# DLRM tower on one core: the layer-1 inputs of blocks 6 and 7 turned by VectorE and TensorE in place of a pass through DRAM

## The chip, the cores and the metric

The kernel runs on one core of a Trainium2 chip. The metric is the device time of one execution in microseconds (us), as the median of the runs. One execution of the kernel before was also taken by the hardware profiler; the times of single instructions come from it.

## The reference

For each of 2048 samples, 27 embedding rows of 128 numbers are looked up, the 351 dot products of every two of them are taken, 16 dense features are appended, and three layers follow:

```python
e = jnp.stack([tbl_f[ids[:, f]] for f in range(27)], axis=1)      # (2048, 27, 128)
z = flat(einsum('bnd,bmd->bnm', e, e))[:, pairs i < j]            # (2048, 351)
h = concatenate([z, dense_ctx], axis=1)                           # (2048, 367)
h = maximum(h @ W_top1 + b_top1, 0)                               # 512
h = maximum(h @ W_top2 + b_top2, 0)                               # 256
y = h @ W_top3                                                    # (2048, 1)
```

All is fp32. The kernel keeps that precision by splitting a matrix into a high part (type fp32r) and the rest, so each product of layers 1 and 2 is three matmuls (hi by hi, lo by hi, hi by lo).

## The kernel before

**Tiling.** The samples go in 8 blocks of 256 (`BLOCKS`, `BLK`), each block in 2 tiles of 128 samples (`TILES`). Of the 27 features, 16 are gathered from their tables by GpSimd's indirect DMAs (`GATHERED`, four features to a group, four groups to a tile, a ring of five groups), and 11 are looked up on TensorE as one-hot products (`ONEHOT`): VectorE compares the ids with row numbers (`masks`), TensorE multiplies the masks with the table. ScalarE copies both from PSUM into `emb`, one buffer for even blocks and one for odd.

**Dots.** A block has 8 dots units (`UNITS`), four to a tile. `dot_unit` makes 32 small products of 27 by 27, one for each of 32 samples; ScalarE's `empty_dots` copies a unit from PSUM to `dots`. Units 0 to 3 of a block are its first tile, and unit 4 waits until every group of its second tile is in `emb`.

**The pass through DRAM.** In `dots` the 27 rows i of a sample lie on partitions, four samples at partitions 0, 32, 64, 96, and (j, sample) along the free side. Layer 1 wants the pairs on partitions and samples along the free side. So `dots_store` writes a block to `dots_dram` (four DMAs), and `z_loads` reads it back into `zT` in another order (four DMAs: three chunks of pairs and a remainder, `I_CHUNKS`). `split_z` then makes `z_hi` and `z_lo`. Blocks 0 to 5 do this while later blocks are computed. Block 6's stores and loads run on SP's queue after block 6 ends. Block 7 is cut into its two tiles: the stores are issued by SP and ACT, the loads by POOL and SP, and `split_z_tile` splits each half.

**Order of work.** Every engine's program is written out by hand and runs in order; semaphores join them. TensorE's loop over a block puts, for each unit u, `tile_group` (four transposes of gathered rows), `dot_unit`, one-hot products of the next block, and one quarter of layer 1 (`layer1(b, m)`, 9 matmuls), layer 2 (24) or layer 3 (16 instructions in the trace) of an earlier block. Block 7 has no next block, so its units stand alone: group, unit 0; group, unit 1, layer 2 of block 5; group, unit 2, layer 3 of block 5; group, units 3, 4, 5; two quarters of block 6's layer 1; units 6, 7. After them come the other two quarters, layer 2 of block 6, `last_layer1` (36 matmuls of block 7, the chunk c outside, the quarter m inside), layer 3 of block 6, `last_layer2` and layer 3 of block 7.

The lines below are those that the steps touch: L426 gather, L477 `empty_group`, L496 `empty_dots`, L512 `relu1`, L526 `relu2`, L657 and L660 `split_z`, L672 and L674 `split_z_tile`, L680 `split_h1`, L768 `tile_group`, L784 `dot_unit`, L790 to L792 the three matmuls of a product, L839 `layer3`.

Of the kernel before, what the change touches and what calls it, by code (L numbers as in the profile page):

```python
# [13 lines left out]
P = 128  # L14
# [13 lines left out]
QUAD = 4  # L28
# [98 lines left out]
LATE_LAYER2_AT, LATE_LAYER3_AT = 1, 2  # L127

LATE_LAYER1_AT = 5
# [16 lines left out]
def build(nc, ids_gather, ids_onehot, dense, tables, w1, b1, w2, b2, w3, y):  # L146
# [6 lines left out]
    with ExitStack() as ctx:  # L153
# [87 lines left out]
        last_out = [sem(f"last_out{q}") for q in range(TILES)]  # L241
        z_in = [sem(f"z_in{c}") for c in range(3)]

        late_z_in = [sem(f"late_z_in{c}") for c in range(3)]
        late_dense_in = sem("late_dense_in")
        last_z_in = [sem(f"last_z_in{c}") for c in range(3)]
# [16 lines left out]
        LAST_HALF = FEATURES * NQ // TILES  # L263

        def dots_store(b, at, src, ng, s):


            dst = bass.AP(dots_dram.tensor, b * P * FEATURES * NQ + at + s * ng,
                          [[FEATURES * QUAD * ng, FEATURES], [QUAD * ng, FEATURES], [1, ng]])
            return dst, src[PAD * s:PAD * s + FEATURES, :].rearrange("p (j g) -> p j g", g=ng)  # L270

        def z_loads(b, at, cols, ng):


            row, first = QUAD * ng, b * P * FEATURES * NQ + at
            for c, (a, z) in enumerate(I_CHUNKS):
                yield c, zT[0:(z - a) * KMAX, c, cols], bass.AP(
                    dots_dram.tensor, first + (STRIDE * a + 1) * row,
                    [[row, KMAX], [STRIDE * row, z - a], [1, row]])
            yield 2, zT[FAR_AT:FAR_AT + 13, 2, cols], bass.AP(  # L280
                dots_dram.tensor, first + (KMAX + 1) * row, [[STRIDE * row, 13], [1, row]])

        def z_loads_tile(q):
            return z_loads(LAST, q * P * LAST_HALF, slice(q * P, (q + 1) * P), NQ // TILES)
# [6 lines left out]


# [12 lines left out]
        def _(sp):  # L305
# [40 lines left out]
            def store_dots(b, at, src, ng, landed, samples_of_quad=range(QUAD)):  # L346
                for s in samples_of_quad:
                    sp.dma_start(*dots_store(b, at, src, ng, s)).then_inc(landed, 16)
# [16 lines left out]
            for b in range(BLOCKS):  # L365
                if b > 0:
                    sp.wait_ge(dots_ps_empty, UNITS * b)
                    store_dots(b - 1, 0, dots[:, (b - 1) % 2, :], NQ, dots_out[(b - 1) % 2], range(QUAD // 2))
                if b < LAST:
                    load_idb(b + 1, IDB_RING)  # L370
                if b > 0:
                    store_dots(b - 1, 0, dots[:, (b - 1) % 2, :], NQ, dots_out[(b - 1) % 2],
                               range(QUAD // 2, QUAD))
                    load_dense(b - 1)
                if b < LAST:
                    load_idb(b + 1, IDB_RING + 1)
                if 2 <= b < LAST:
                    store_y(b - 2)
                if b < LAST:
                    for f in range(IDB_RING + 2, NO):  # L380
                        load_idb(b + 1, f)
# [4 lines left out]
            sp.wait_ge(dots_out[(LAST - 1) % 2], 16 * QUAD * ((LAST - 1) // 2 + 1))  # L386
            for c, dst, src in z_loads(LAST - 1, 0, slice(0, BLK), NQ):
                sp.dma_start(dst, src).then_inc(z_in[c], 16)

            for q in range(TILES):  # L390
                sp.wait_ge(dots_ps_empty, UNITS * LAST + UNITS_TILE * (q + 1))

                store_dots(LAST, q * P * LAST_HALF, dots[:, LAST % 2, q * LAST_HALF:(q + 1) * LAST_HALF],
                           NQ // TILES, last_out[q], range(QUAD) if q == 0 else range(QUAD // 2))
                if q == 0:
                    store_y(LAST - 2)

            sp.wait_ge(z_split, 3 * LAST)
            sp.wait_ge(last_out[TILES - 1], 16 * QUAD)
            for c, dst, src in z_loads_tile(TILES - 1):  # L400
                if c < 2:
                    sp.dma_start(dst, src).then_inc(last_z_in[c], 16)
# [6 lines left out]
        def _(pool):  # L409
# [20 lines left out]

            pool.wait_ge(z_split, 3 * LAST)
            nc.gpsimd.dma_start(*dense_load(LAST)).then_inc(late_dense_in, 16)
            pool.wait_ge(last_out[0], 16 * QUAD)
            for c, dst, src in z_loads_tile(0):
                nc.gpsimd.dma_start(dst, src).then_inc(late_z_in[c], 16)
            pool.wait_ge(last_out[TILES - 1], 16 * QUAD)
            for c, dst, src in z_loads_tile(TILES - 1):
                if c == 2:
                    nc.gpsimd.dma_start(dst, src).then_inc(last_z_in[c], 16)

        @block.scalar
        def _(act):
# [38 lines left out]
            def empty_dots(b, u):  # L481
# [7 lines left out]
                if b < LAST:  # L489
                    dst = dots[:, b % 2, :].rearrange("p (j g) -> p j g", g=NQ)  # L490
                    at = u * UNIT_Q
                else:
                    q = u // UNITS_TILE
                    dst = dots[:, b % 2, :].rearrange("p (q j g) -> p q j g", q=TILES, j=FEATURES)[:, q]
                    at = u % UNITS_TILE * UNIT_Q
# [484 lines left out]
```

## Time and profile before

| | us |
|---|---|
| median of 3 runs (362.18 to 363.26) | 362.64 |
| the profiled execution | 362.8 |
| its span (first to last instruction) | 361.0 |
| TensorE matmul busy | 331.5 (92%) |
| VectorE busy | 258.3 (72%) |
| ScalarE busy | 142.9 (40%) |
| GpSimd busy | 251.0 (70%) |

The span lies inside the profiled execution; 1.8 us are around it. Matmuls are pipelined, so their busy time overlaps the next one's and a busy TensorE is not one at its peak. The granted clock of TensorE is 1.00 of 2.4 GHz over most of the span and lower in one place near the end. Times in the views count from the span's start.

### The profile page before, as it was taken

The numbers are of one execution on the slowest core, as the hardware profiler recorded it, in microseconds if no ns is written. First come the engines' busy times: TensorE is split into PE (matmuls) and PEld (weight loads), VectorE is DVE, ScalarE is ACT, GpSimd is POOL, SyncE is SP. The second block draws the span as 40 slices with busy tenths as digits, with TensorE's granted clock in tenths as the row PEclk, the third lists the DMA queues.
The fourth block names the chain that finished last, engine by engine and source line by source line (L and its number), as shares of the span: only waits on it lengthen the run. The fifth ranks groups of instructions, "written<-read, shape, count | busy, mean of one in ns | idle before, by whom it ended". The sixth has DMA issues, their size and how long they took to land.

```text
span 361.0 us, 14567 instructions
## 1 busy us (share of the span) xinstructions
PE 331.5 (92%) x6379; PEld 309.8 (86%) x6379; DVE 258.3 (72%) x789; ACT 142.9 (40%) x260; POOL 251.0 (70%) x270
## 2 busy tenths in 40 slices
PE   2777899999999999999999999999999999986866
PEld 2766789989999999998999999999999999975865
DVE  6999859998976596677966697768976697612032
ACT  5577824632433333243324343243433433343212
POOL 5777777777777777777777777777777777773210
PEclk9999999999999999999999999999999999998899
DMA  7995283456433754356333853456443754253420
GB/s 202 273 246 139 53 219 101 96 135 153 129 90 83 171 144 84 101 115 174 101 84 85 175 148 84 93 126 166 107 87 88 174 140 85 67 139 81 77 43 0
DMA packets 52596, 43.86 MB, mean 121 GB/s; under 512 B 33273, under 2 KB 46635, under 8 KB 52534
## 3 DMA queue, kind: packets, MB, share of 16 engines
q1 hardware_dynamic: 40191, 23.54, 28.0%
q0 software_dynamic: 8448, 17.05, 19.6%
q10 hardware_dynamic: 3894, 2.34, 2.3%
q8 instruction: 50, 0.82, 0.9%
q14 instruction: 13, 0.10, 0.1%
HBM read 36.93 MB, written 5.98 MB: 119 GB/s over the span
## 4 chain that ended last, share of the span: by engine, by line
POOL 45%; PE 24%; issue 16%; DVE 9%; DMA 3%; ACT 1%; ACTq 0%; DVEq 0%; SPq 0%
POOL rows L426 45%; PE onehot_ps L757 7%; PE onehot_ps L758 6%; PE dots_ps L784 5%; DVE mask L627 4%; DVE tab_lo L633 3%; PE tile_ps L768 2%; DMA dots_dram<-dots 1%; DVE h_hi L627 1%; DVE h_lo L627 1%; PE mlp_ps L790 1%; PE mlp_ps L791 1%; PE mlp_ps L792 1%; DMA rows<-tbl,idx 1%; DMA zT<-dots_dram 1%
## 5 line engine op out<-in xcount | busy, mean ns | idle before, releaser
L426 POOL DMA_INDIRECT rows<-tbl,idx x256 | 246.2, 962 | 80.5 <-issue 76.6
L627 DVE TENSOR_SCALAR mask<-idb,cmp 125x256 fp32r<-125x256 int32 x616 | 192.0, 382 | 33.5 <-PE onehot_ps L758 30.5
L757 PE MATMUL onehot_ps<-mask,tab_hi 125*128 125x256 f32 x666 | 170.8, 295 | 7.5 <-DVE tab_lo L633 6.5
L758 PE MATMUL onehot_ps<-mask,tab_lo 125*128 125x256 f32 x666 | 163.9, 285 | 0.0
L757 PEld LDWEIGHTS onehot_ps<-mask,tab_hi 125*128 125x128 f32 x666 | 127.9, 192 | 11.5 <-DVE tab_lo L633 7.6
L758 PEld LDWEIGHTS onehot_ps<-mask,tab_lo 125*128 125x128 f32 x666 | 128.4, 193 | 0.0
L477 ACT COPY emb<-tile_ps 128x512 f32<-128x512 f32 x64 | 43.0, 673 | 50.8 <-PE tile_ps L768 41.6
L784 PEld LDWEIGHTS dots_ps<-emb 128*27 128x27 f32 x4096 | 45.7, 106 | 17.1 <-issue 14.5
L468 ACT COPY emb<-onehot_ps 128x512 f32<-128x512 f32 (+1 forms) x48 | 38.1, 793 | 52.6 <-PE onehot_ps L758 52.6
L784 PE MATMUL dots_ps<-emb 128*27 128x27 f32 x4096 | 54.8, 194 | 4.2 <-issue 2.5
L768 PE MATMUL tile_ps<-ident,rows 128*128 128x128 f32 x256 | 38.8, 273 | 3.1 <-DMA rows<-tbl,idx 3.1
L680 DVE SCALAR_TENSOR_TENSOR h_lo<-mlp_ps,h_hi 128x512 fp32r<-128x512 f32 x14 | 9.6, 691 | 41.6 <-ACT h_hi L512 41.6
L768 PEld LDWEIGHTS tile_ps<-ident,rows 128*128 128x128 f32 x256 | 29.4, 141 | 4.7 <-issue 4.7
L496 ACT COPY dots<-dots_ps 128x216 f32<-128x216 f32 x64 | 21.7, 339 | 28.3 <-PE dots_ps L784 27.6
L790 PE MATMUL mlp_ps<-z_hi,w_hi 125*128 125x256 f32 (+1 forms) x84 | 24.6, 293 | 0.0
L512 ACT ACTIVATE h_hi<-mlp_ps 128x512 fp32r<-128x512 f32 x14 | 8.3, 597 | 41.0 <-PE mlp_ps L792 41.0
L791 PE MATMUL mlp_ps<-z_hi,w_lo 125*128 125x256 f32 (+1 forms) x84 | 24.3, 290 | 0.0
L792 PE MATMUL mlp_ps<-z_lo,w_hi 125*128 125x256 f32 (+1 forms) x84 | 24.3, 289 | 0.0
L790 PE MATMUL mlp_ps<-h_hi,w_hi 128*128 128x256 f32 x64 | 18.2, 285 | 1.4 <-DVE h_lo L680 1.4
L791 PE MATMUL mlp_ps<-h_hi,w_lo 128*128 128x256 f32 x64 | 17.9, 280 | 0.0
L792 PE MATMUL mlp_ps<-h_lo,w_hi 128*128 128x256 f32 x64 | 17.9, 279 | 0.0
L790 PEld LDWEIGHTS mlp_ps<-z_hi,w_hi 125*128 125x128 f32 (+1 forms) x84 | 16.8, 200 | 0.1
(82 smaller groups left out, 242.1 us busy)
## 6 DMA issues: line engine op xcount, KB each, us to landing
idb<-ids_onehot SPq DMA_DIRECT2D x77, 128.0 KB
dots_dram<-dots SPq DMA_DIRECT2D x28, 182.2 KB
emb<-tbl SPq DMA_DIRECT2D x11, 448.0 KB
rows<-tbl,idx POOLq DMA_INDIRECT x256
zT<-dots_dram ACTq DMA_DIRECT2D x12, 117.0 KB
zT<-dots_dram ACTq DMA_DIRECT2D x6, 104.0 KB
emb<-tbl SPq DMA_DIRECT2D x11, 52.0 KB
dots_dram<-dots SPq DMA_DIRECT2D x6, 91.1 KB
```

What stands on the lines that cost most here:

```text
L426: nc.gpsimd.indirect_dma_start(rows[:, n % RING, i, :], None, tables[feature][:, :], bass.IndirectOffsetOnAxis(idx[:, at:at + 1], 0)).then ...
L468: nc.scalar.copy(samples[b % 2][:, :, NG + a:NG + z], onehot_ps[:, pair(b, v) % 2, 0:(z - a) * BLK].rearrange("p (k b) -> p b k", k=z - a) ...
L477: nc.scalar.copy(samples[b % 2][:, q * P:(q + 1) * P, at:at + GROUP], tile_ps[:, n % 2, :].rearrange("p (k b) -> p b k", k=GROUP)).then_in ...
L496: nc.scalar.copy(dst[:, :, at:at + UNIT_Q], dots_ps[:, u % 2, 0:UNIT_Q * FEATURES].rearrange("p (c j) -> p j c", c=UNIT_Q)).then_inc(dots_ ...
L627: made = nc.vector.tensor_scalar(masks_at[mask_slot(n)][0:VP, c, :], ids[0:VP, :], cmp[0:VP, at:at + 1], None, ALU.is_equal)
L757: nc.tensor.matmul(out, tab_hi[0:VP, f, at, :], ones, start=(at == 0), stop=False)
L758: done = nc.tensor.matmul(out, tab_lo[0:VP, f, at, :], ones, start=False, stop=(at == CHUNKS - 1))
L768: done = nc.tensor.transpose(tile_ps[:, n % 2, i * P:(i + 1) * P], rows[:, n % RING, i, :], ident[:, :])
L784: done = nc.tensor.matmul(dots_ps[PAD * s:PAD * s + FEATURES, u % 2, i * FEATURES:(i + 1) * FEATURES], sample, sample, start=True, stop=True)
L790: nc.tensor.matmul(out, w_hi, x_hi, start=first, stop=False)
L791: nc.tensor.matmul(out, w_lo, x_hi, start=False, stop=False)
L792: return nc.tensor.matmul(out, w_hi, x_lo, start=False, stop=last)
```

## The change

Blocks 6 and 7 no longer pass through `dots_dram`. For each of their four tiles (k = 0 to 3) VectorE turns `dots` in 32 by 32 blocks (`turn`: 864 columns), so that samples lie on partitions. VectorE and ScalarE then drop the padding from 32 to 27 (`pack_end` is ScalarE's part, 351 columns, VectorE's has 378) and pick the pairs in layer 1's order (`rows_of`, `rows_end`). TensorE transposes the three chunks into PSUM (`chip_transposes`, three instructions to a tile). ScalarE takes the high part from there (`chip_hi`), VectorE the rest (`chip_lo`). Dense features and the column of ones are put into the rows ahead of the transposes, by four DMAs on SP and one memset.

The diff, cut:

```diff
+CHIP_BLOCKS = [BLOCKS - 2, BLOCKS - 1]
+CHIP_TILES = TILES * len(CHIP_BLOCKS)
+CUT = 14
...
+        turned = [emb[:, 0, k * FEATURES * PAD:(k + 1) * FEATURES * PAD].rearrange("p (j i) -> p j i", i=PAD)
+                  for k in range(2)]
...
+            def load_chip_dense():
+                sp.wait_ge(dots_ps_full, UNITS * LAST)
+                for k in range(CHIP_TILES):
+                    sp.dma_start(z_rows[:, k, 0:2, DENSE_AT:DENSE_AT + DENSE_HALF],
+                                 dense_chip[k * P:(k + 1) * P, :].rearrange("p (c r) -> p c r", c=2)
+                                 ).then_inc(chip_dense_in, 16)
...
-            sp.wait_ge(dots_out[(LAST - 1) % 2], 16 * QUAD * ((LAST - 1) // 2 + 1))
-            for c, dst, src in z_loads(LAST - 1, 0, slice(0, BLK), NQ):
-                sp.dma_start(dst, src).then_inc(z_in[c], 16)
-            for q in range(TILES):
-                sp.wait_ge(dots_ps_empty, UNITS * LAST + UNITS_TILE * (q + 1))
-                store_dots(LAST, q * P * LAST_HALF, dots[:, LAST % 2, q * LAST_HALF:(q + 1) * LAST_HALF],
-                           NQ // TILES, last_out[q], range(QUAD) if q == 0 else range(QUAD // 2))
...
+            def pack_end(k):
+                act.wait_ge(chip_turned, k + 1)
+                nc.scalar.copy(packed[k][:, CUT * FEATURES:].rearrange("p (j i) -> p j i", i=FEATURES),
+                               turned[k % 2][:, CUT:, 0:FEATURES]).then_inc(chip_packed_act, 1)
+            def rows_end(k):
+                act.wait_ge(chip_packed_act, k + 1)
+                a, z = I_CHUNKS[2]
+                nc.scalar.copy(z_rows[:, k, 2, 0:(z - a) * KMAX].rearrange("p (k i) -> p k i", i=z - a),
+                               packed[k][:, STRIDE * a + 1:STRIDE * z + 1].rearrange(
+                                   "p (i k) -> p k i", k=STRIDE)[:, 0:KMAX, :]).then_inc(chip_rows_act, 1)
+            def chip_hi(k):
+                act.wait_ge(chip_ps_full, k + 1)
+                nc.scalar.copy(chip_z(k)[0], chip_ps_all(k)).then_inc(chip_hi_ready, 1)
...
+            def turn(k):
+                b, q = CHIP_BLOCKS[k // TILES], k % TILES
+                dve.wait_ge(dots_ps_empty, UNITS * b + UNITS_TILE * (q + 1))
+                if k >= 2:
+                    dve.wait_ge(chip_packed_act, k - 1)
+                    dve.wait_ge(chip_packed, k - 1)
+                nc.vector.transpose(turned[k % 2], dots[:, b % 2, :].rearrange("p (j g) -> p j g", g=NQ)[
+                    :, :, q * PAD:(q + 1) * PAD]).then_inc(chip_turned, 1)
+                dve.wait_ge(chip_turned, k + 1)
+                nc.vector.tensor_copy(packed[k][:, 0:CUT * FEATURES].rearrange("p (j i) -> p j i", i=FEATURES),
+                                      turned[k % 2][:, 0:CUT, 0:FEATURES]).then_inc(chip_packed, 1)
+            def rows_of(k):
+                dve.wait_ge(chip_packed, k + 1)
...
+                for c, (a, z) in enumerate(I_CHUNKS[:2]):
+                    if c == 1:
+                        dve.wait_ge(chip_packed_act, k + 1)
...
+            def chip_lo(k):
+                dve.wait_ge(chip_hi_ready, k + 1)
+                hi, lo = chip_z(k)
+                nc.vector.tensor_tensor(lo, chip_ps_all(k), hi.bitcast(f32), ALU.subtract).then_inc(chip_split, 1)
...
+            def chip_transposes(k):
+                if k == 0:
+                    pe.wait_ge(onehot_ps_empty, pair(BLOCKS, 0))
+                    pe.wait_ge(chip_ones, 1)
+                    pe.wait_ge(chip_dense_in, 16 * CHIP_TILES)
+                if k >= 2:
+                    pe.wait_ge(chip_split, k - 1)
+                pe.wait_ge(chip_rows, k + 1)
+                pe.wait_ge(chip_rows_act, k + 1)
+                for c in range(3):
+                    done = nc.tensor.transpose(chip_ps(k, c), z_rows[:, k, c, :], ident[:, :])
+                done.then_inc(chip_ps_full, 1)
...
+            tile_group(NT - 1, 0)
+            dot_unit(LAST, 0)
+            layer2(LAST - 2)
+            tile_group(NT - 1, 1)
+            dot_unit(LAST, 1)
+            chip_transposes(0)
+            chip_transposes(1)
+            layer3(LAST - 2)
+            tile_group(NT - 1, 2)
+            dot_unit(LAST, 2)
+            layer1(LAST - 1, 0)
+            layer1(LAST - 1, 1)
+            tile_group(NT - 1, 3)
+            dot_unit(LAST, 3)
+            dot_unit(LAST, 4)
+            layer1(LAST - 1, 2)
+            dot_unit(LAST, 5)
+            dot_unit(LAST, 6)
+            layer1(LAST - 1, 3)
+            dot_unit(LAST, 7)
+            layer2(LAST - 1, [0])
+            chip_transposes(2)
+            chip_transposes(3)
+            layer2(LAST - 1, [1])
             last_layer1()
```

In `last_layer1` the loops change places (the quarter m outside, the chunk c inside), and it waits once, for all four tiles' splits.

How the instructions stand now, at three places. First VectorE after the last masks. Before, it split block 6 (256 columns at once), then block 7 by tiles:

```order
L657 CAST z_hi<-zT 125x256
L660 TENSOR_TENSOR z_lo<-zT,z_hi 125x256
L657 CAST z_hi<-zT 125x256
L660 TENSOR_TENSOR z_lo<-zT,z_hi 125x256
L657 CAST z_hi<-zT 118x256
L660 TENSOR_TENSOR z_lo<-zT,z_hi 118x256
L680 SCALAR_TENSOR_TENSOR h_lo<-mlp_ps,h_hi 128x512 x2
```

With the change the same place reads (the second half, tiles 2 and 3 with the splits of `h1` between them):

```order
L735 SCALAR_TENSOR_TENSOR h_lo<-mlp_ps,h_hi 128x512
L707 STREAM_TRANSPOSE emb<-dots 128x864
L710 COPY emb<-emb 128x378
L715 COPY emb<-emb 128x13
L721 COPY emb<-emb 128x117 x2
L735 SCALAR_TENSOR_TENSOR h_lo<-mlp_ps,h_hi 128x512
L707 STREAM_TRANSPOSE emb<-dots 128x864
L710 COPY emb<-emb 128x378
L715 COPY emb<-emb 128x13
L721 COPY emb<-emb 128x117 x2
L730 TENSOR_TENSOR tab_hi<-onehot_ps,tab_hi 125x3x128 x2
```

The turn of the last tile stands behind the second split of `h1`; the last tile's remainder is the last step ahead of `last_layer1` on this engine. (`tab_hi` is reused as the place of block 7's split; it was the one-hot table.)

Second, TensorE ahead of the last gathered group. With the change it reads, between layer 2 of block 5 and layer 1 of block 6:

```order
L830 MATMUL tile_ps<-ident,rows 128x128 x4
L846 MATMUL dots_ps<-emb 27x27 x32
L928 MATMUL onehot_ps<-ident,emb 125x128 x6
L903 MATMUL mlp_ps<-h,w_sb 1x64 x8
L830 MATMUL tile_ps<-ident,rows 128x128 x4
L846 MATMUL dots_ps<-emb 27x27 x32
```

Behind the last row stand 18 matmuls of layer 1 (quarters 0 and 1 of block 6), and only then the last group's four transposes; before, no layer 1 and no transpose of `emb` stood ahead of that group.

Third, ScalarE, from the copy of unit 0 of block 7 on, with the change:

```order
L494 COPY dots<-dots_ps 128x27x8
L511 COPY emb<-emb 128x351
L517 COPY emb<-emb 128x104
L511 COPY emb<-emb 128x351
L517 COPY emb<-emb 128x104
L541 ACTIVATE h<-mlp_ps,b_sb 128x256 x2
L480 COPY emb<-tile_ps 128x128x4
L494 COPY dots<-dots_ps 128x27x8
L523 CAST z_hi<-onehot_ps 125x3x128 x2
L546 COPY h<-mlp_ps 97x64
```

The four copies of `emb` for tiles 0 and 1 are new and stand behind unit 0's copy; `relu2` of block 5 and the next group's copy stand behind them.

## Rows read from the trace of the kernel before

**Rows 1.** the page, part 4 by engine, and the gathers' group of part 5

```profile
POOL 45%; PE 24%; issue 16%; DVE 9%; DMA 3%; ACT 1%; ACTq 0%; DVEq 0%; SPq 0%
...
L426 POOL DMA_INDIRECT rows<-tbl,idx x256 | 246.2, 962 | 80.5 <-issue 76.6
```

**Rows 2.** the chain that ended last, 326 us to the end: start us, us, what

```profile
327.11 2.63 DMA rows<-tbl,idx
...
335.05 0.21 PE mlp_ps L791
...
338.10 1.25 PE dots_ps L784 x84
...
339.38 0.35 ACT dots L496
...
340.58 5.21 DMA dots_dram<-dots
...
345.87 2.62 DMA zT<-dots_dram
...
349.21 0.36 PE tile_ps L790
...
353.75 0.55 PE dots_ps L839 x16
...
354.62 0.12 PE mlp_ps L791
...
358.00 0.68 PE mlp_ps L839 x11
```

**Rows 3.** timeline of TensorE: start us, us, engine, line, what, count, [idle before]

```profile
329.87 0.63 PE L768 MATMUL tile_ps<-ident,rows 128*128 128x128 f32 x4 [1.81 <-DMA rows<-tbl,idx]
...
333.63 0.91 PE L784 MATMUL dots_ps<-emb 128*27 128x27 f32 x58 [1.26 <-issue]
...
338.03 1.29 PE L784 MATMUL dots_ps<-emb 128*27 128x27 f32 x128
...
349.21 0.36 PE L790 MATMUL tile_ps<-z_hi,w_hi 125*128 125x256 f32 x1 [3.04 <-DVE z_lo L674]
```

**Rows 4.** windows of TensorE: stretch, us, busy (count), granted clock, DMA share, GB/s

```profile
328.00:330.45 2.45, 0.64 (x11) 1.00 0.18 52
330.45:337.27 6.82, 5.56 (x206) 0.50 0.41 62
```

**Rows 5.** groups by line and shape, 318 us to the end, VectorE: busy us, mean ns | idle

```profile
L680 DVE SCALAR_TENSOR_TENSOR h_lo<-mlp_ps,h_hi 128x512 fp32r<-128x512 f32 x2 | 1.3, 686 | 12.6 <-ACT h_hi L512 12.6
...
L674 DVE TENSOR_TENSOR z_lo<-zT,z_hi 125x128 fp32r<-125x128 f32 x4 | 1.2, 293 | 0.1
...
L672 DVE CAST z_hi<-zT 125x128 fp32r<-125x128 f32 x4 | 0.9, 223 | 3.7 <-DMA zT<-dots_dram 3.7
L660 DVE TENSOR_TENSOR z_lo<-zT,z_hi 125x256 fp32r<-125x256 f32 x2 | 0.8, 425 | 0.1
...
L657 DVE CAST z_hi<-zT 125x256 fp32r<-125x256 f32 x2 | 0.6, 294 | 9.9 <-DMA zT<-dots_dram 9.9
```

**Rows 6.** timeline of VectorE, then of ScalarE: the last masks, three of ScalarE's copies

```profile
315.66 1.79 DVE L627 TENSOR_SCALAR mask<-idb,cmp 125x256 fp32r<-125x256 int32 x6
...
320.63 0.34 ACT L496 COPY dots<-dots_ps 128x216 f32<-128x216 f32 x1 [1.18 <-PE dots_ps L784]
...
326.06 0.47 ACT L526 ACTIVATE h<-mlp_ps,b_sb 128x256 f32<-128x256 f32 x1 [0.88 <-PE mlp_ps L792]
...
330.54 0.68 ACT L477 COPY emb<-tile_ps 128x512 f32<-128x512 f32 x1 [2.12 <-PE tile_ps L768]
```

**Rows 7.** timeline of SP's queue, stores and loads of block 6

```profile
316.00 4.56 SPq L348 DMA_DIRECT2D dots_dram<-dots  x4
...
323.85 3.05 SPq L388 DMA_DIRECT2D zT<-dots_dram  x4
```

**Rows 8.** the page, part 3: the queue of kind instruction

```profile
q8 instruction: 50, 0.82, 0.9%
```

More of the change, by code:

```diff
@@ L561, in _ @@
             empty_onehot(0, PAIRS - 1)
-            for b in range(BLOCKS):
+            for b in range(LAST):
                 for u in range(UNITS):
@@ L598, in _ @@
                             relu2(b - 1)
-            act.wait_ge(dots_ps_empty, UNITS * BLOCKS)
-            for s in range(QUAD // 2, QUAD):
-                act.dma_start(*dots_store(LAST, (TILES - 1) * P * LAST_HALF, dots[:, LAST % 2, (TILES - 1) * LAST_HALF:],
-                                          NQ // TILES, s)).then_inc(last_out[TILES - 1], 16)
-            for k in range(M1 // 2):
-                relu1(LAST - 1, k)
+            empty_group(NT - 1, 0)
+            empty_dots(LAST, 0)
+            pack_end(0)
+            rows_end(0)
+            pack_end(1)
+            rows_end(1)
+            relu2(LAST - 2)
+            empty_group(NT - 1, 1)
+            empty_dots(LAST, 1)
+            chip_hi(0)
+            chip_hi(1)
+            empty_y(LAST - 2)
+            empty_group(NT - 1, 2)
+            empty_dots(LAST, 2)
+            relu1(LAST - 1, 0)
+            empty_group(NT - 1, 3)
+            empty_dots(LAST, 3)
+            empty_dots(LAST, 4)
+            empty_dots(LAST, 5)
+            empty_dots(LAST, 6)
+            pack_end(2)
+            relu1(LAST - 1, 1)
+            empty_dots(LAST, 7)
+            rows_end(2)
+            pack_end(3)
+            rows_end(3)
+            chip_hi(2)
+            chip_hi(3)
             relu2(LAST - 1)
@@ L727, in _ @@
                         write_ones()
-            for c in range(3):
-                split_z(LAST - 1, c)
-            for k in range(M1 // 2):
-                split_h1(LAST - 1, k)
-            for q in range(TILES):
-                for c in range(3):
-                    split_z_tile(q, c)
+            chip_ones_column()
+            for k in range(TILES):
+                turn(k)
+                rows_of(k)
+            for k in range(TILES):
+                chip_lo(k)
+            split_h1(LAST - 1, 0)
+            turn(2)
+            rows_of(2)
+            split_h1(LAST - 1, 1)
+            turn(3)
+            rows_of(3)
+            chip_lo(2)
+            chip_lo(3)
             for m in range(M1):
@@ L830, in layer3 @@
                     for q in range(QUAD):
-                        if b < LAST:
+                        if b not in CHIP_BLOCKS:
                             at = q * NQ // QUAD
```

211 lines of the change are left out of this document (92 added, 119 removed).

## Prediction

> **What bounds the kernel now.** I read the page's chain first. GpSimd holds 45% of it, all in the gathers: 256 of 962 ns each [rows 1], and between two of them the engine waits for nothing the profile shows. Nothing in the change touches that part, so everything up to the last gather's landing stays. The chain from there shows what can move [rows 2]. The last gather is issued at 327.11 us, and its rows land 2.63 us later; TensorE turns that group at 329.87 [rows 3] and the span ends at 361.0. These last 31 us are a serial tail in three stretches:
>
> - **A**, 329.87 to 339.38: the last group, units 3 to 7 of block 7, two quarters of block 6's layer 1, all on TensorE.
> - **B**, 339.38 to 349.21: block 7's second tile goes to DRAM and back. The store takes 5.21 us on the chain and the load 2.62, and TensorE waits.
> - **C**, 349.21 to the end: 36 matmuls, layer 3, 24 matmuls, layer 3, the store of y. The change leaves C's work as it is.
>
> Stretch A is longer than its work. A unit takes 1.29 / 2 = 0.65 us where two stand together, and a matmul of 256 columns starts 0.12 us after the last one in C but 0.21 us after it in A [rows 2, 3]. The windows show why: the granted clock is 0.50 from 330.45 to 337.27, that is 1.2 GHz and not 2.4, and in the 2.45 us ahead of the fall TensorE had been busy for 0.64 us [rows 4]. Besides, there is a stall of 1.26 us inside unit 5, the third of three units in a row, which no semaphore explains [rows 3].
>
> **Stretch A, the chip turns ahead of the last group.** The new work for tiles 0 and 1 must be done before 329.87, since TensorE and ScalarE take it in order ahead of the last group. I price it from rows. VectorE: 128 columns of a subtraction take 0.29 us and 256 take 0.43, so 1.05 ns a column and 0.16 fixed; a cast takes 0.22 and 0.29, so 0.55 ns and 0.15 [rows 5]. ScalarE: 216 columns 0.34, 512 columns 0.68, so 1.15 ns and 0.09 [rows 6].
>
> - `turn`, 864 columns. The trace has no such operation. Bounds: the cast's rate, 0.63 us, and two passes at the subtraction's rate, 1.97. I take one pass, 1.06, since most rows of VectorE lie near 1 ns a column.
> - VectorE's copies of 378, 13 and twice 117 columns: by the cast's rate 0.36, 0.16, 0.21, 0.21; by the subtraction's 0.56, 0.17, 0.28, 0.28. I take about 1.15 together, nearer the slow end, for their strides.
> - ScalarE's copies of 351 and 104: 0.49 and 0.21. The high part, 384 columns: 0.53. VectorE's remainder, 384 columns: 0.56. TensorE's three transposes: three quarters of a group's 0.63, so 0.47 [rows 3].
>
> VectorE is through its masks at 315.66 + 1.79 = 317.45 and turns tile 0 at once, but ScalarE's part stands behind unit 0's copy, which ends at 320.97 [rows 6]. So: ScalarE 320.97 to 321.7 for tile 0; VectorE finishes tile 0 at 321.75, turns tile 1 to 322.85, both copy to about 323.7. ScalarE then has `relu2` (twice 0.47), the next group (0.68), unit 1 (0.34), two high parts: 326.8. VectorE's second remainder ends near 327.4. TensorE meanwhile: layer 2 of block 5 (24 by 0.12 = 2.9) from 320.4 to 323.3, group and unit 1 to 324.6, six transposes to 325.6, layer 3 to 326.2, group and unit 2 to 327.5, then two quarters of layer 1 (18 by 0.12 = 2.2) to 329.7. The last group lands at 329.74. **The cover holds with some 0.1 us to spare**: this step costs nothing, and if tile 1's rows come 1 us later the last group starts nearly 1 us later too. The dense rows come by four DMAs on SP, free since block 6's stores are gone; four stores of block 6 took 4.56 us to issue from 316.00 and four loads 3.05 [rows 7], so with a landing like the 2.62 us above they are there at 323.2, 1.5 us before the transposes ask.
>
> **Stretch A, after the last group.** Group 0.63, unit 3 0.65, unit 4 after the group's copy (0.68 from 330.54, so 331.27), a quarter 1.08, units 5 and 6 1.29, a quarter 1.08, unit 7 0.65: the last dots are done at 336.05 if nothing stalls and the clock stays. The stall: before, 1.26 us in the third unit in a row [rows 3]; now at most two stand together, so from 0 to 1.26 again. I take 0.65, about half. The Trainium skill, page "Runtime: NRT & Kernel Launch", section "Instruction fetch mechanics", says that instructions are fetched ahead in blocks of 256 and that this is mostly hidden; the page of the profile has such a queue of 50 packets [rows 8]. By that rule the stall would be 0 and the sum 0.65 us lower; the 1.26 us inside a unit speak against counting on it. I put the clock at 1.00, because two quarters of layer 1 now fill the 2.2 us before 329.7, where TensorE stood idle for 1.81 us [rows 3]. Last dots: 336.7 for 339.3, **term A −2.6 us**.
>
> **Stretch B, tile 3 on the chip.** From the last dots (call it 0): the copy of unit 7 to 0.4. `split_h1` stands ahead of the turn on VectorE; its input, `relu1`, follows the quarter that ended 0.65 before, so it runs to 0.75 (686 ns, [rows 5]). Turn to 1.85; copies to 3.0, ScalarE's beside them; transposes 3.55; high part 4.1; remainder 4.7. TensorE puts half of layer 2 (12 matmuls) between transposes and `last_layer1`: 3.55 + 1.44 = 5.0. So 5.0 us, with hops of 0.05 to 0.1 us between engines inside, take the place of 9.83 (349.21 − 339.38 [rows 2]): **term B −4.8 us**. The half of layer 2 hides 0.3 us of the remainder; without it nothing is lost.
>
> **Stretch C.** The same matmuls; the quarter outside the chunk only lets `relu1` start earlier, where it was not waited for. Term 0, bounds −0.3 to +0.3.
>
> Sum −2.6 − 4.8 = −7.4; I take 0.3 back for seven hops more than I drew: **−7.1**. The profiled execution would be 362.8 − 7.1 = 355.7, and as it lies 0.16 above the median, the median 362.64 − 7.1 = **355.5 us**.
>
> **Rivals.**
>
> 1. *The turn is a slow instruction.* At 1.97 us, 0.9 more: +0.9 in B, and +0.8 ahead of the last group, as the spare is 0.1. 357.2. Nothing in the trace speaks against it, as no turn is there. The Trainium skill, page "VectorE: DVE Perf Modes", section "The three transpose paths", gives 311 ns for 128 by 128 in bf16; 6.75 times that, an estimate by this page, is 2.1 us, and by it the sum would be about −5.3. No run here shows it yet. Chance 13%.
> 2. *The clock falls again for one stretch.* The likely place is B: TensorE has 24 matmuls and six transposes in 5 us. If as long a stretch at 0.50 follows as the 6.82 us before [rows 4], most of the 36 matmuls of `last_layer1` start every 0.21 and not 0.12: 36 by 0.09 = +3.2, so 358.7. Against it: before, TensorE was idle for 3.04 us ahead of 349.21 [rows 3] and C still ran at 0.12 [rows 2]. Chance 17%.
> 3. *The end on the other side: the clock stays at 0.50 from the last group to the end.* On the path are 18 + 24 + 36 + 24 = 102 matmuls by 0.09 = 9.2 us, and five units some 0.2 longer: +10, so 365.7, slower. It decides from 7.1 / 0.09 = 79 matmuls on. The trace had one fall there, and its clock came back after 6.82 us [rows 4]. Chance 3%.
> 4. *The cover breaks:* ScalarE's queue or the dense rows hold the transposes, and the last group waits behind them on TensorE. Late by 3 us, the sum is −4.1: 358.5; late by 7 it is no change. Chance 5%, of which 2 for no change.
>
> That blocks 6 and 7 still touch DRAM can be ruled out: SP and POOL have no store or load of `dots_dram` left after block 6.
>
> **How the numbers follow.** The forecast has 62%: 354.0 (turn and copies at the cast's rate, −0.8, and no stall, −0.65) to 356.5. The range must hold 80%, so it takes rival 1 and most of rival 2 in: 353.9 to 358.7. A measurement here can tell about 0.3%, 1.1 us. All cases but rival 3 and the end of rival 4 lie more than that below: faster 0.95, same 0.02, slower 0.03.
>
> **What would show it.** In the changed kernel: the last group starts within 0.3 us of its landing; the clock shows 1.00 between 327 us and the end; the last dots near 336.7; turns near 1.06 us, four of them; `last_layer1` starts some 5 us after the last dots. Wrong, if the last group starts over 1 us after its rows are there, or if a stretch at 0.50 lies on the last dots or on `last_layer1`, or if the last gather itself lands at another time, since with block 6's stores gone the DMA queues are emptier there.

## The result and the profile after

The kernel with the change takes **357.39 us** (median of 4 runs, 356.6 to 358.13) against 362.91 for the kernel before (4 runs, 362.18 to 363.26): a ratio of 0.985 [0.9823, 0.9877], 5.5 us less. A later comparison (below) gave 0.9829 [0.9795, 0.9862]. The prediction was 355.5 us, 7.1 us less, with a range of 353.9 to 358.7. Between the profiled executions, 362.8 and 356.6, the difference is 6.2 us. By the prediction's own stretches:

| us from the span's start | before | predicted | with the change |
|---|---|---|---|
| TensorE starts the last group | 329.87 | 329.87 | 330.79 |
| last dots end | 339.38 | 336.7 | 338.30 |
| `last_layer1` starts | 349.21 | 341.7 | 343.03 |
| span ends | 361.0 | 353.9 | 354.8 |

In the row "last dots end", 339.38 is the start of the copy behind the last dots, as in the prediction; TensorE's own row ends at 339.32, so 0.06 us could stand in B and not in the stretch ahead of it. With the change 338.30 is TensorE's row. So the last group starts 0.92 later, group to last dots takes 7.51 in place of 9.51 (predicted 6.83), stretch B 4.73 in place of 9.83 (predicted 5.0), stretch C 11.77 in place of 11.79: +0.92 − 2.00 − 5.10 − 0.02 = −6.2. The medians differ by 0.7 us less than the profiled executions, mostly because the profiled one with the change is the fastest of its four (356.6 for a median of 357.39).

First the page with the change: the granted clock in 40 slices, the instruction queue, the chain by engine and the gathers' group.

```profile
PEclk9999999999999999999999999999999999999999
...
q8 instruction: 50, 0.82, 0.9%
...
PE 78%; DVE 14%; DMA 3%; issue 2%; ACT 1%; SPq 0%; ACTq 0%; DVEq 0%
...
L439 POOL DMA_INDIRECT rows<-tbl,idx x256 | 245.4, 959 | 80.2 <-issue 77.1
```

The gathers cost what they did [rows 1], but GpSimd has gone from the chain (45% before): the chain now runs back through TensorE and the masks of VectorE, not through the gathers. TensorE's timeline with the change (start us, us, engine, line, what, count, [idle before]):

```profile
320.69 0.98 PE L846 MATMUL dots_ps<-emb 128*27 128x27 f32 x64 [0.41 <-ACT emb L471]
...
325.91 0.89 PE L928 MATMUL onehot_ps<-ident,emb 128*125 128x128 f32 x6
...
328.54 0.39 PE L852 MATMUL mlp_ps<-z_hi,w_hi 125*128 125x256 f32 x1
...
330.79 0.60 PE L830 MATMUL tile_ps<-ident,rows 128*128 128x128 f32 x4
331.32 0.74 PE L846 MATMUL dots_ps<-emb 128*27 128x27 f32 x64
332.24 0.73 PE L846 MATMUL dots_ps<-emb 128*27 128x27 f32 x64 [0.18 <-issue]
...
334.17 1.05 PE L846 MATMUL dots_ps<-emb 128*27 128x27 f32 x99
335.96 0.41 PE L846 MATMUL dots_ps<-emb 128*27 128x27 f32 x29 [0.74 <-issue]
...
337.56 0.74 PE L846 MATMUL dots_ps<-emb 128*27 128x27 f32 x64
339.86 0.49 PE L928 MATMUL onehot_ps<-ident,emb 128*125 128x128 f32 x3
341.22 0.56 PE L928 MATMUL onehot_ps<-ident,emb 128*125 128x128 f32 x3 [0.87 <-DVE emb L721]
...
343.03 0.36 PE L852 MATMUL tile_ps<-tab_hi,w_hi 125*128 125x256 f32 x1
```

The last group has no idle ahead of it, where before there were 1.81 us of waiting for the gather [rows 3]. From unit 0 of block 7 on, TensorE works without a wait until the group, 10.1 us; the chip's transposes at 325.91 and layer 1 at 328.54 wait for nothing either. Behind the group there is one stall that no semaphore explains, 0.74 us inside unit 6. (The 0.18 ahead of unit 4 ends just behind ScalarE's copy of the group, which runs from 331.49 to 332.15.) The windows answer to [rows 4] (stretch, us, busy (count) of TensorE, its weight loads, VectorE, ScalarE, GpSimd, then granted clock, DMA share, GB/s):

```profile
318.00:331.00 13.00, 12.57 (x285) 11.42 (x285) 6.33 (x17) 7.44 (x18) 7.03 (x8) 1.00 0.21 49
331.00:338.30 7.30, 6.37 (x343) 5.66 (x341) 2.94 (x6) 3.45 (x8) 0.00 (x0) 1.00 0.02 4
338.30:343.03 4.73, 3.86 (x31) 3.60 (x31) 3.86 (x8) 2.74 (x7) 0.00 (x0) 1.00 0.00 2
```

TensorE is busy for 12.57 of 13.00 us ahead of the group, and its clock stays at 1.00, that is 2.4 GHz, where before it was 0.50 for 6.82 us. VectorE's timeline, the last masks and the first turn, then the second split of `h1`, tile 3 and its remainder:

```profile
317.25 1.79 DVE L658 TENSOR_SCALAR mask<-idb,cmp 125x256 fp32r<-125x256 int32 x6
318.98 1.06 DVE L707 STREAM_TRANSPOSE emb<-dots 128x864 f32<-128x864 f32 x1
...
338.30 0.69 DVE L735 SCALAR_TENSOR_TENSOR h_lo<-mlp_ps,h_hi 128x512 fp32r<-128x512 f32 x1 [0.72 <-ACT h_hi L527]
338.91 1.07 DVE L707 STREAM_TRANSPOSE emb<-dots 128x864 f32<-128x864 f32 x1
340.01 0.36 DVE L710 COPY emb<-emb 128x378 f32<-128x378 f32 x1
340.40 0.17 DVE L715 COPY emb<-emb 128x13 f32<-128x13 f32 x1
340.49 0.62 DVE L721 COPY emb<-emb 128x117 f32<-128x117 f32 x2
...
342.33 0.56 DVE L730 TENSOR_TENSOR tab_hi<-onehot_ps,tab_hi 125x384 fp32r<-125x384 f32 x1 [0.46 <-ACT tab_hi L523]
```

The turn takes 1.06 to 1.08 us in all four places. The last masks stand 1.59 us later than before [rows 6], and everything of TensorE's tail with them.

### The profile page after: what moved, and what is told of

It is laid out like the page before. It is cut to its first block, busy times and chain, and to the rows that moved or that the text cites. A ratio compares the mean times of both kernels' runs of the same rounds, so it can differ in the third digit from the quotient of the medians.

```text
span 354.8 us, 14592 instructions
## 1 busy us (share of the span) xinstructions
PE 333.2 (94%) x6391; PEld 310.8 (88%) x6391; DVE 264.6 (75%) x796; ACT 147.2 (41%) x272; POOL 246.1 (69%) x263
## 4 chain that ended last, share of the span: by engine, by line
PE 78%; DVE 14%; DMA 3%; issue 2%; ACT 1%; SPq 0%; ACTq 0%; DVEq 0%
PE onehot_ps L819 22%; PE onehot_ps L820 19%; PE dots_ps L846 13%; DVE mask L658 7%; PE tile_ps L830 7%; PE mlp_ps L852 5%; PE mlp_ps L854 5%; PE mlp_ps L853 5%; DVE tab_lo L664 2%; DMA zT<-dots_dram 2%; DMA dots_dram<-dots 1%; DVE h_hi L658 1%; DVE h_lo L658 1%; PE mlp_ps L903 1%; DMA h<-ids_onehot 0%
```

## The experiments

Each was timed beside the kernel before on the same chip, in three sets on three chips, where that kernel's medians were 363.98, 364.28 and 364.27 us. Across sets the ratios compare better than the times.

Two theories of the 0.92 us stood first. T: TensorE's work from unit 0 to the last group binds, so less of it brings the group forward. G: the last gather binds, and its rows come when they come. A third theory concerns the stalls marked "issue": they lie where TensorE's instruction stream passes from one block to the next. TensorE has 6391 matmuls and 6391 weight loads with the change, and the instruction queue 50 packets of 16,384 bytes; 12,782 / 50 = 255.6, so 256 a packet.

**1. The change once more** (`after_again`, no edit).

> The changed kernel once more, nothing edited. Theory T (TensorE sets the tail: from unit 0 of block 7 to the last dots it has no idle time to speak of, and the last gather waits for it): ratio to the kernel before 0.983 to 0.988, and in the trace the last group starts over 1 us after the last gather's rows are there (first trace: landing 328.33, start 330.79). Theory G (the gathers set the tail, as predicted, and the first trace had a late TensorE by chance): the last group starts within 0.3 us of the landing, and the time falls near 355.5 us, ratio 0.980.

357.7 us (356.48 to 358.18), 0.9829 [0.9795, 0.9862]. TensorE's timeline:

```profile
319.84 0.90 PE L846 MATMUL dots_ps<-emb 128*27 128x27 f32 x64 [0.40 <-issue]
...
330.89 0.63 PE L830 MATMUL tile_ps<-ident,rows 128*128 128x128 f32 x4 [0.76 <-DMA rows<-tbl,idx]
...
335.84 0.41 PE L846 MATMUL dots_ps<-emb 128*27 128x27 f32 x29 [0.55 <-issue]
```

The same program, but here unit 0 starts 0.85 earlier, the last gather is issued 1.00 later (327.22 for 326.22), its rows land 3.53 us later, at 330.75, and TensorE waits for them. In the first trace the last packet of that gather ended at 328.33, 2.46 us before TensorE was free for the group. So neither theory holds alone: the group starts at the later of the two, and which one that is changes from one execution to the next.

**2. Less work ahead of the group** (`after_half_l2`, `before_half_l2`: layer 2 of block 5 with chunks 0 and 2 alone).

```diff
+                cs = (0, 2) if b == LAST - 2 else range(M1)
...
-                    for c in range(M1):
+                    for c in cs:
...
-                                       h1_hi[:, c, :], h1_lo[:, c, :], c == 0, c == M1 - 1)
+                                       h1_hi[:, c, :], h1_lo[:, c, :], c == 0, c == cs[-1])
```

> The changed kernel with 12 of the 24 matmuls of block 5's layer 2 left out (two of its four chunks are not added), ahead of the last group: 12 by 0.119 us = 1.4 us less work on TensorE. Theory T: the last group starts 1.4 us earlier against the masks of block 6, and the time falls by 1.2 to 1.6 us against the changed kernel. Theory G: no change (under 0.3 us), since the group waits for the gather.

> The kernel before with the same 12 matmuls of block 5's layer 2 left out. Both theories: no change against the kernel before (under 0.4 us), since there TensorE stood idle for 1.81 us ahead of the last group and waited for the gather. If it is faster by over 1 us, then the gathers did not bind the kernel before either.

358.43 (357.63 to 359.41), 0.9847 [0.9811, 0.9883]: not told apart from the whole change. The kernel before: 363.57, 0.9992 [0.9958, 1.0026], no change. So T alone fails: 1.4 us of work taken away brought nothing, where T had 1.2 to 1.6 us. Ahead of the group, at 331.29 here, two new waits (0.49 for instructions, 0.32 for a split) eat 0.81 of it, and behind it the stalls became larger and moved. The changed kernel with half of that layer 2, TensorE:

```profile
332.75 0.66 PE L846 MATMUL dots_ps<-emb 128*27 128x27 f32 x56 [0.19 <-issue]
334.35 0.26 PE L846 MATMUL dots_ps<-emb 128*27 128x27 f32 x8 [0.94 <-issue]
335.80 1.15 PE L846 MATMUL dots_ps<-emb 128*27 128x27 f32 x111
338.08 0.32 PE L846 MATMUL dots_ps<-emb 128*27 128x27 f32 x17 [1.13 <-issue]
```

Twelve matmuls fewer, and the stall of unit 6 stands 12 matmuls further on: after 111 of the 128 of units 5 and 6, where with the change it stood after 99. From one stalled start to the next, 8 + 9 + 111 = 128 matmuls with their weight loads, are 256 instructions.

The kernel before with half of that layer 2, TensorE:

```profile
323.62 0.97 PE L784 MATMUL dots_ps<-emb 128*27 128x27 f32 x64 [0.41 <-ACT emb L468]
...
330.91 0.63 PE L768 MATMUL tile_ps<-ident,rows 128*128 128x128 f32 x4 [0.42 <-DMA rows<-tbl,idx]
```

Up to unit 0 of block 7 this is the kernel before, and that unit started at 319.09 there. The wait for the last gather is 0.42 here, with 1.4 us of work left out. With that work in, TensorE would have come about 1 us behind the rows, an estimate from these two numbers: even in the kernel before the slack of 1.81 us was that of one execution.

**3. The last quarter between units 5 and 6** (`even`, and again as `even_again`, beside the runs of the third set), so that unit 6's instructions have more time.

```diff
             dot_unit(LAST, 5)
+            layer1(LAST - 1, 3)
             dot_unit(LAST, 6)
-            layer1(LAST - 1, 3)
             dot_unit(LAST, 7)
```

(ScalarE's `empty_dots(LAST, 6)` moves behind `relu1(LAST - 1, 1)` with it.)

> The changed kernel with the last quarter of block 6's layer 1 between units 5 and 6, not between 6 and 7 (ScalarE's relu1 and its copies follow). Theory S (the 0.74 us stall inside unit 6 comes of units that stand together; TensorE's instructions are not there in time): the stall falls to under 0.2 us, and the second split of h1 no longer stands ahead of the last turn, so 0.7 to 1.0 us faster than the changed kernel. Rival (the stall has another cause, or moves into unit 7): no change, or a stall of 0.5 us or more in unit 7.

> The kernel even once more, nothing edited, beside the others on one chip. If the move of the last quarter is a gain: ratio to the kernel before 0.979 to 0.984, the last dots to last_layer1 in 4.5 to 4.7 us. If its first 356.68 us were chance: ratio 0.984 or more, as the changed kernel.

356.68 (356.2 to 358.54), 0.9812 [0.9775, 0.985], and 357.44 (356.77 to 358.5), 0.9821 [0.9779, 0.9862]: not told apart from the change; the 0.7 to 1.0 us expected of `even` are not shown. TensorE in `even`, then in `even_again`:

```profile
318.99 0.98 PE L846 MATMUL dots_ps<-emb 128*27 128x27 f32 x64 [0.41 <-ACT emb L471]
...
329.73 0.63 PE L830 MATMUL tile_ps<-ident,rows 128*128 128x128 f32 x4 [0.48 <-DMA rows<-tbl,idx]
330.28 1.44 PE L846 MATMUL dots_ps<-emb 128*27 128x27 f32 x108
333.50 0.35 PE L846 MATMUL dots_ps<-emb 128*27 128x27 f32 x20 [1.78 <-issue]
```

```profile
321.40 0.97 PE L846 MATMUL dots_ps<-emb 128*27 128x27 f32 x64 [0.41 <-ACT emb L471]
...
331.51 0.60 PE L830 MATMUL tile_ps<-ident,rows 128*128 128x128 f32 x4
...
334.31 0.35 PE L846 MATMUL dots_ps<-emb 128*27 128x27 f32 x20 [0.78 <-issue]
```

The stall of unit 6 is gone, and one has come at the block boundary before it: 20 matmuls of unit 4, 9 of the quarter, 64 + 35 = 128 further on lies the place in unit 6 where the changed kernel stalled. The two executions also show what the program does not set: unit 0 starts at 318.99 in one and at 321.40 in the other, the group 1.78 apart. The stall after the group is 1.78 in one and 0.78 in the other.

**4. The block boundaries shifted** (`even_shift48`: `even` with 24 small matmuls, 48 instructions, ahead of TensorE's program).

```diff
+            for _ in range(24):
+                nc.tensor.matmul(tile_ps[:, 0, 0:64], ident_r, first_idf[:, 0:64], start=True, stop=True)
```

> The kernel with the last quarter between units 5 and 6 (label even), plus 24 small matmuls of 64 columns at TensorE's start, where it waits some 4 us for the first tables: 48 instructions that nobody reads, so the work of the tail is the same and only where the instruction blocks (12,758 instructions in 50 packets, 255 each) begin in it moves. Theory I (after the last group TensorE waits for instructions: a block is there some 3.6 us after the one before it was begun): the block that begins 16 instructions ahead of the last group now begins inside unit 2, its successor is fetched before the group waits, the 1.96 us stall inside unit 4 goes, and 1.2 to 2.2 us are saved against even. Rival (the stalls have nothing to do with the blocks): same as even within 0.4 us.

358.56 (357.42 to 360.4), 0.9842 [0.9791, 0.9894]. The 1.2 to 2.2 us expected were not saved, but the place moved as the theory has it. By the count the boundaries now lie 24 matmuls earlier in unit 4 and in unit 6, where nothing stalls (group to last dots 6.58 us, 8.55 in `even`), and the next one falls on the third matmul of layer 2. There it stalls:

```profile
340.44 0.28 PE L854 MATMUL mlp_ps<-h_lo,w_hi 128*128 128x256 f32 x1 [1.59 <-issue]
```

So most of what unit 4 gained is lost again one boundary later. The gathers also ran later in this execution (the last was issued at 328.60, in `even` at 327.00).

**5. Units 3 to 6 in a row, both quarters behind them** (`quarters_late`).

```diff
-            layer1(LAST - 1, 2)
             dot_unit(LAST, 5)
             dot_unit(LAST, 6)
+            layer1(LAST - 1, 2)
             layer1(LAST - 1, 3)
```

> The changed kernel with both late quarters of block 6's layer 1 between units 6 and 7, so that units 3 to 6 stand together; only TensorE's order differs. Theory I: the four units use up their instructions before the next block is there, the stalls after the last group grow from 0.9 to about 2 us, and the kernel is 0.7 to 1.3 us slower than the changed kernel. Rival (the place of the quarters is of no account as the work is the same): within 0.4 us of it.

360.64 (357.72 to 361.26), 0.9874 [0.9819, 0.993]. More than expected by the median, though the interval overlaps that of the change. TensorE:

```profile
330.81 1.43 PE L846 MATMUL dots_ps<-emb 128*27 128x27 f32 x108
333.75 1.38 PE L846 MATMUL dots_ps<-emb 128*27 128x27 f32 x128 [1.50 <-issue]
337.48 0.49 PE L846 MATMUL dots_ps<-emb 128*27 128x27 f32 x20 [2.35 <-issue]
```

This is the plainest view of the stall. 128 matmuls (256 instructions) take 1.38 us, and the next one comes 3.73 us after the first of them: in this row of 27-column matmuls the supply of instructions is the limit. In `after_half_l2` the same step is 338.08 − 334.35 = 3.73. Besides, the granted clock is 0.50 (1.2 GHz) from 336.25 to 343.08 here, so the loss in time is not the stalls' alone.

The packets of the instruction queue, read one by one from the traces, bear this out. Between the two stalls above, a packet begins at 334.86, 1.11 us behind the restart at 333.75; it ends at 336.04; TensorE goes on 1.44 us later, at 337.48: 1.11 + 1.18 + 1.44 = 3.73. The 14 traces have 18 stalls of 0.49 us and more without a releaser from 318 us on, and each ends 1.19 to 1.52 us behind the end of such a packet. Counted over TensorE's matmuls and weight loads from the start, the instruction behind each of them has 11,713, 12,225, 12,481 or 12,737 ahead of it, whatever the edit, and in the kernel before too (12,225, at 333.63). These numbers are 256 or 512 apart.

**6. One more turn of tile 3, and of tile 1** (`turn3_twice`, `turn1_twice`; the second with k == 1).

```diff
+                if k == 3:
+                    nc.vector.transpose(turned[(k + 1) % 2], dots[:, b % 2, :].rearrange("p (j g) -> p j g", g=NQ)[
+                        :, :, q * PAD:(q + 1) * PAD])
```

> The changed kernel with the turn of the last tile issued twice, the first time into the other buffer, which is free by then: 1.07 us more on VectorE after the last dots. If that turn lies on the path to the end (as predicted): 0.9 to 1.1 us slower than the changed kernel, and last_layer1 starts 5.8 us after the last dots and not 4.7. If layer 2 on TensorE binds there: no change.

> The changed kernel with the turn of tile 1 of block 6 issued twice: 1.07 us more on VectorE ahead of the last group. By the prediction (cover with 0.1 us to spare) the last group starts about 0.9 us later. By theory T of the first runs (TensorE is busy from unit 0 on and the rows of tile 1 were ready 0.6 us before it asked for them): 0.3 to 0.6 us later. If the gather bound it in most runs: no change. All within 1 us of the changed kernel.

Tile 3: 359.44 (358.33 to 361.12), 0.9859 [0.9807, 0.9912]. Stretch B is 340.34 to 346.41, 6.07 us for 4.73, and TensorE's wait for tile 3's rows grew from 0.87 to 1.82 us:

```profile
344.21 0.56 PE L931 MATMUL onehot_ps<-ident,emb 128*125 128x128 f32 x3 [1.82 <-DVE emb L724]
```

The turn is on the path in stretch B, nearly with its whole 1.07: the wait grew by 0.95. The rest of the 1.34 us falls together with the granted clock, which is 0.50 from 345.54 on, for 3.41 us. By time alone the kernel is not told apart from the change (the intervals overlap). Tile 1: 358.47 (357.97 to 359.27), 0.9841 [0.98, 0.9881], the change's time within 1.1 us. From unit 0 to the group are 10.37 us for 10.10, with one wait of 0.36 for the split of tile 1: ahead of the group a turn is hidden but for some 0.3.

**7. Block 7 alone on the chip** (`block7_only`): block 6's stores and loads on SP as before the change, TensorE's units, quarters and layer 2 of block 6 in the old order.

```diff
-CHIP_BLOCKS = [BLOCKS - 2, BLOCKS - 1]
+CHIP_BLOCKS = [BLOCKS - 1]
...
+            store_dots(LAST - 1, range(QUAD))
+            load_dense(LAST - 1)
```

> Only block 7 is turned on the chip; block 6 passes through DRAM as before, and its four quarters of layer 1 stand where they stood in the kernel before (two behind unit 5, two behind unit 7). If the gain is term B alone (the second tile's way through DRAM, 9.8 us down to some 5): 4 to 5 us faster than the kernel before, 0.5 to 1.5 us slower than the changed kernel. If block 6's turns ahead of the last group are what gives term A its 2.6 us: 2 us or more slower than the changed kernel.

360.11 (358.65 to 363.51, 12 runs), 0.9889 [0.9855, 0.9922]. That is between the two forecasts: 4.2 us under the kernel before, and by the ratios 1.4 to 2.2 us over the change.

**8. Both blocks on the chip, the quarters in the old order** (`chip_old_order`; layer 2 of block 6 stands whole behind the transposes again, and VectorE's and ScalarE's steps follow).

```diff
-            layer1(LAST - 1, 0)
-            layer1(LAST - 1, 1)
             tile_group(NT - 1, 3)
             dot_unit(LAST, 3)
             dot_unit(LAST, 4)
-            layer1(LAST - 1, 2)
             dot_unit(LAST, 5)
+            layer1(LAST - 1, 0)
+            layer1(LAST - 1, 1)
             dot_unit(LAST, 6)
-            layer1(LAST - 1, 3)
             dot_unit(LAST, 7)
+            layer1(LAST - 1, 2)
+            layer1(LAST - 1, 3)
-            layer2(LAST - 1, [0])
             chip_transposes(2)
             chip_transposes(3)
-            layer2(LAST - 1, [1])
+            layer2(LAST - 1)
```

> Both blocks turned on the chip as in the changed kernel, but block 6's four quarters of layer 1 stand where the kernel before had them: none ahead of the last group, two behind unit 5, two behind unit 7. Theory O (block 6's turns pay only because the quarters can then stand elsewhere): as slow as block7_only, 2 to 3 us slower than the changed kernel, with a stall of over 1.2 us inside unit 5 and, in the profiled run, the granted clock at 0.50 from about 331. Rival (taking block 6's stores and loads out of DRAM is itself what pays): within 0.7 us of the changed kernel.

361.01 (359.34 to 361.72, 8 runs), 0.9906 [0.9869, 0.9942]. TensorE in `chip_old_order`:

```profile
330.98 1.08 PE L830 MATMUL tile_ps<-ident,rows 128*128 128x128 f32 x4 [1.46 <-DMA rows<-tbl,idx]
331.99 1.84 PE L846 MATMUL dots_ps<-emb 128*27 128x27 f32 x127
334.70 0.75 PE L846 MATMUL dots_ps<-emb 128*27 128x27 f32 x65 [0.87 <-issue]
...
337.74 1.29 PE L846 MATMUL dots_ps<-emb 128*27 128x27 f32 x128
...
341.22 1.14 PE L928 MATMUL onehot_ps<-ident,emb 128*125 128x128 f32 x6
...
344.16 0.39 PE L852 MATMUL mlp_ps<-h_hi,w_hi 128*128 128x256 f32 x1 [1.08 <-DVE h_lo L735]
...
346.39 0.28 PE L852 MATMUL tile_ps<-tab_hi,w_hi 125*128 125x256 f32 x1
```

and in the windows of the same kernel, columns as above:

```profile
327.00:330.62 3.62, 2.16 (x86) 1.46 (x84) 1.02 (x2) 1.98 (x6) 1.89 (x2) 1.00 0.19 56
330.62:334.03 3.41, 2.86 (x131) 2.42 (x131) 0.63 (x1) 1.01 (x2) 0.00 (x0) 0.50 0.02 5
```

The stall is 0.87 us, not the 1.2 expected. The idle ahead of the group is back, and so is the clock of 0.50 behind it, 3.41 us long here (6.83 in `block7_only`, from 331.05 on, behind 1.59 us of idle). Against `even_again` beside it the two intervals are disjoint, 3.6 us by the medians; against the first interval of the change they touch.

Most of the loss lies elsewhere, though. In the old order two quarters of block 6 and all 24 matmuls of its layer 2 stand behind the last dots, with a wait of 1.08 us for the split of `h1`. Stretch B is then 346.39 − 339.03 = 7.36 us, where the change has 4.73; in `block7_only` it is 7.32. Before the change the same two quarters stood under the pass through DRAM and cost nothing. From the profiled execution with the change to this one, the span grows by 3.3 us: 0.19 to the start of the group, 0.54 from there to the last dots, where the fallen clock and the stall are (no run parts these two), and 2.63 in stretch B.

Experiments 7 and 8 together: turning block 7 alone is worth some 4 us by the times, of which its stretch B has 2.5 in the profiled executions; turning block 6 too is worth nothing that shows by itself; and the order that it allows 2.0 to 3.6 us (by the ratios against the change's 0.985 and 0.9829, and by the medians against `even_again`), most of it, by these two executions, in stretch B: two quarters fill TensorE's idle time ahead of the last group, and none follows the last dots. No run moves the quarters without layer 2.

**9. `even` with layer 2 of block 5 ahead of unit 0** (`even_l2_first`), to use TensorE's idle there.

```diff
+            layer2(LAST - 2)
             dot_unit(LAST, 0)
-            layer2(LAST - 2)
```

(and ScalarE's `empty_dots(LAST, 0)` behind `relu2`.)

> The kernel even with block 5's layer 2 ahead of unit 0 of block 7, so that TensorE has work while ScalarE copies the last one-hot products (a gap of 0.4 to 0.7 us in every trace), and ScalarE's copies of tiles 0 and 1 ahead of unit 0's copy. If TensorE's work ahead of the last group binds: 0.3 to 0.6 us faster than even. If the gather or the supply of instructions binds: within 0.3 us of it.

356.53 (355.16 to 359.4), 0.9785 [0.9743, 0.9827], the lowest median of all, 0.9 us under `even_again` beside it; but the intervals overlap, and its profiled execution is the one of 359.4 (last gather issued at 329.06, clock 0.50 for 3.41 us from 335.55). Whether it beats `even`, or the change, is open.

## Why the prediction was right, and where it was off

The measured 357.39 lies inside the stated range, 1.9 us above the forecast and outside the band of 354.0 to 356.5 that had 62%. The sizes were near in two stretches of three; the mechanism ahead of the last group was not as drawn.

- **Stretch B, −4.8: right, −5.1 measured.** Each price held: turn 1.06 (1.06 to 1.08), VectorE's four copies 1.15 (0.36 + 0.17 + 0.62), remainder 0.56 (0.56), high part 0.53 (0.48), three transposes 0.47 (0.49 to 0.56). One copy was missed: ScalarE's 104 columns were put at 0.21 and take 0.37 to 0.41; VectorE's copies beside them hide it. The Trainium skill, page "Vector Engine (DVE) Microarchitecture Reference", section "3.8 The reshape front-end and per-opcode configuration", says that the 32 by 32 transpose sustains one element per cycle per lane. The trace agrees in so far as a column of the turn takes as long as one of a subtraction: 864 columns at 1.05 ns and 0.16 fixed make 1.07. The 0.3 us for hops was not needed. The band's lower end took 0.8 off for the turn and the copies at the cast's rate, where their own prices give 0.43 + 0.21 = 0.64. But the 5.0 holds only with the order of TensorE that the change has: in the old order B is 7.3 (experiments 7 and 8), which the prediction did not name.
- **"The cover holds … this step costs nothing": this is the step that failed**, by 0.92 us in the profiled execution. The prediction's own sign for it came: wrong, if the last group starts over 1 us after its rows are there. They were there at 328.33, the group started 2.46 us later, and TensorE bound, not the gather. (The gather's time was taken as fixed too, and it was issued 0.89 us earlier than before.) The work was not undersized: from unit 0 to the group 10.1 us measured, 329.7 − 319.09 = 10.6 drawn, the excess mostly in unit 0, which takes 0.90 up to layer 2 where 1.3 was drawn. What was wrong is the start, 319.09, a number of one execution that was taken as given. With the change it was 320.69 and 319.84, in `even` and its repeat 318.99 and 321.40, and in `before_half_l2`, the kernel before up to there, 323.62. The kernel before had 1.81 us of idle ahead of the group to take that up; the change fills it with 18 matmuls, so a late TensorE is now late at the end. ScalarE's queue and the dense rows, which rival 4 feared, held nothing: neither the transposes nor layer 1 waited.
- **Term A, −2.6 after the group: −2.0.** The stall was 0.74 for the 0.65 taken. The two quarters take 1.27 and 1.26 us between units for 1.08, 0.37 together, and the rest is spread over the units. The range of 0 to 1.26 for the stall held here, but its reason (how many units stand in a row) only in part: where it falls is set by the 256-instruction boundary (experiments 2 to 4), and how large it is by when the packet with the next 256 arrives.
- **The clock stayed at 1.00** from 318 to 343 us, as forecast. It did in most executions: the granted clock on record for a whole run is 0.999 or 1.00 in nine of ten runs of the change and in 3 of the 47 runs of the kernel before beside the experiments. Those three took 361.68 to 363.19 us, the nine 356.48 to 358.18, so 4 to 5 us of the gain are there with the clock up on both sides. For the reason given, that layer 1 fills the idle, speak experiments 7 and 8: with 1.59 and 1.46 us of idle ahead of the group, the clock falls behind it. In `before_half_l2`, with 0.42 us of it, the clock did not fall there. It is no proof: in `quarters_late` the clock fell too, 6 us behind a wait of 0.52 and 2.5 behind a stall of 1.50, while in `even` a stall of 1.78 brought no fall.
- **Rivals.** 1 (a slow turn) is excluded by the 1.06. 2 (a fall in stretch B) did not come here; in `turn3_twice` one did, 0.50 for 3.41 us from 345.54. 3 did not come. 4 came in another shape, by TensorE's own lateness, and for 0.92 us.

Open: why TensorE reaches unit 0 up to 4.5 us apart in executions whose TensorE program is the same up to there (319.09 in the kernel before and 323.62 in `before_half_l2`, 318.99 in `even` and 323.13 in `turn1_twice`), which was not tried. It is not a matter of the tail: unit 0 of block 6 already starts between 280.98 and 284.86 in these traces. Why the same boundary costs 0.78 in `even_again` and 1.78 in `even` is open by one step less: the packet with the next 256 instructions begins 2.09 us behind the boundary before it in the one and 3.49 in the other, where 0.5 to 1.2 is usual in the tails. What held these packets back is not known. It was not TensorE's wait for the gather alone, since `even_again` had none and `after_again`, with 0.76, had its packet early.

## What to carry to other kernels

Work moved into an idle gap on the path is free only as far as that gap is not already the slack for a late engine: take the gap's two ends from several executions, not one. A pass through DRAM at the very end of a kernel was worth turning on the chip here, where the pieces sum to half the pass; then look at what else stood under the pass, for it comes onto the path. A pass that other work covers was worth nothing until the order changed with it. In a row of very small matmuls count instructions, not columns.

## What the runs showed of the hardware

TensorE can run out of instructions. 256 of them (128 matmuls of 27 columns and their weight loads) execute in 1.3 to 1.4 us, but twice came 3.73 us after the 256 ahead of them; the stalls after the last group were 0.55 to 2.35 us, with no releaser, and moved one for one with instructions added or removed ahead of them. In the tails of these traces the packet with the next 256 begins mostly 0.5 to 1.2 us behind the first instruction of the block under way, takes 0.9 to 1.6, and is first executed from 1.19 us behind its end on. The Trainium skill, page "Runtime: NRT & Kernel Launch", section "Instruction fetch mechanics", has the block of 256 and says the cost of crossing one is mostly hidden. The block's size agrees with the 255.6 instructions a packet; that it is hidden does not hold in this tail.
